# Last stage of a one-layer tower: first chunk prepared in four token parts, last result in two halves, each store behind the next integers, h1's load one step later

**Profiler page.** The page is one execution under the profiler, slowest core; times in us unless marked ns, Lnnn a source line. Parts: engine busy times, 40 slices in busy tenths (PEclk is TensorE's granted clock), DMA queues, the critical chain, the costliest instruction groups (busy, mean ns, idle before and its releaser), DMA issues. The chain is left out here.

```text
span 1693.6 us, 26388 instructions
## 1 busy us (share of the span) xinstructions
PE 1488.4 (88%) x8153; PEld 894.4 (53%) x8182; DVE 1369.8 (81%) x2123; ACT 1029.8 (61%) x1922; POOL 504.2 (30%) x332
## 2 busy tenths in 40 slices
PE   3699999999986799999999999887777883999998
PEld 1466666666665344444444444333333332888887
DVE  7899999999997777777777777799999996554444
ACT  5589999999996432222222222699999993333332
POOL 2588888888874000000000000122222331000000
PEclk9899999999998799999999999999999996999999
DMA  4023223233222233333333333488888743478886
GB/s 155 28 103 115 102 99 110 107 114 107 103 92 99 100 128 132 137 148 124 124 149 136 124 136 148 175 300 301 302 300 300 258 149 119 135 267 304 323 315 236
DMA packets 100441, 283.87 MB, mean 168 GB/s; under 512 B 18207, under 2 KB 36134, under 8 KB 100262
## 3 DMA queue, kind: packets, MB, share of 16 engines
q1 hardware_dynamic: 76462, 247.98, 40.7%
q0 software_dynamic: 6144, 16.79, 3.3%
q10 hardware_dynamic: 17784, 18.49, 3.2%
HBM read 143.90 MB, written 139.30 MB: 167 GB/s over the span
## 5 line engine op out<-in xcount | busy, mean ns | idle before, releaser
L902 PE MATMUL unit_ps<-x_parts,ffn 128*128 (+1 forms) x1152 | 438.5, 381 | 67.4 <-ACT hd_gate L1211 63.5
L903 PE MATMUL unit_ps<-x_parts,ffn 128*128 (+1 forms) x1152 | 437.5, 380 | 0.0
L904 PE MATMUL unit_ps<-x_parts,ffn 128*128 (+1 forms) x1152 | 437.4, 380 | 0.0
L1242 POOL TENSOR_SCALAR hd_sigq<-hd_sig 128x1024 uint16<-128x1024 f32 x96 | 100.3, 1044 | 768.6 <-ACT hd_sig L1215 546.0
L978 ACT ACTIVATE gu_up<-unit_ps 128x1024 f32<-128x1024 f32 x96 | 98.3, 1024 | 358.2 <-PE unit_ps L904 358.2
L902 PEld LDWEIGHTS unit_ps<-x_parts,ffn 128*128 128x128 f16 x1152 | 112.7, 98 | 238.3 <-ACT hd_gate L1211 84.0
L1381 PE MATMUL dn_ps<-down_weights,dn_hi 128*128 128x256 f16 x768 | 210.9, 275 | 13.0 <-DVE dn_lo L1396 12.8
L1382 PE MATMUL dn_ps<-down_weights,dn_hi 128*128 128x256 f16 x768 | 210.7, 274 | 0.0
L1383 PE MATMUL dn_ps<-down_weights,dn_lo 128*128 128x256 f16 x768 | 210.7, 274 | 0.0
L1359 ACT ACTIVATE dn_int<-x_parts,factor 128x3072 int16<-128x3072 f32 x32 | 91.3, 2855 | 180.0 <-DMA x_parts<-prod_scratch 61.0
L904 PEld LDWEIGHTS unit_ps<-x_parts,ffn 128*128 128x128 f16 x1152 | 112.9, 98 | 134.3 <-issue 1.1
(11 more groups left out here) (188 smaller groups left out, 2883.1 us busy)
## 6 DMA issues: line engine op xcount, KB each, us to landing
up_scratch<-gu_up SPq DMA_DIRECT2D x96, 512.0 KB, 2.6
prod_scratch<-hd_prod SPq DMA_DIRECT2D x72, 512.0 KB, 3.5
x_parts<-prod_scratch SPq DMA_DIRECT2D x24, 1536.0 KB, 8.9
bridge<-up_scratch SPq DMA_DIRECT2D x64, 512.0 KB, 4.8
h_scratch<-h SPq DMA_DIRECT2D x32, 512.0 KB, 2.6
x2t_scratch<-x2t SPq DMA_DIRECT2D x32, 512.0 KB, 2.7
bridge<-x2t_scratch SPq DMA_DIRECT2D x32, 512.0 KB, 3.9
hd_up_last<-up_scratch SPq DMA_DIRECT2D x32, 512.0 KB, 4.8
```

Source lines behind the costliest of these rows:

```text
L902: pe.matmul(ps[:, i * CH:(i + 1) * CH], wa, hi, start=(h == 0), stop=False)
L903: pe.matmul(ps[:, i * CH:(i + 1) * CH], wa, lo, start=False, stop=False)
L904: mm = pe.matmul(ps[:, i * CH:(i + 1) * CH], wb, hi, start=False, stop=(h == KH - 1))
```

**Starting point.**

| what | value |
|---|---|
| median of 3 runs | 1695.64 us (1695.27 to 1696.23) |
| the profiled execution's own time | 1695.35 us |
| its span | 1693.6 us |
| PE busy | 1488.4 us, 88% of the span |
| DVE busy | 1369.8 us, 81% |
| ACT busy | 1029.8 us, 61% |
| three passes of the last stage's matmuls, 768 each | 210.9, 210.7, 210.7 us |
| integers of the last stage (ACT), 32 | 91.3 us, 2855 ns each |
| HBM read and written | 143.90 and 139.30 MB |

**Task.**

```python
    def act_qdq(x):
        scale = jnp.maximum(jnp.max(jnp.abs(x)) / qmax, 1e-12)
        return jnp.clip(jnp.round(x / scale), -qmax - 1.0, qmax) * scale
    ...
        o = act_qdq(gate * up)
        return o @ lpbq_dequant(w_down).T
    ...
    h = h + _L0_attn_ref(_layernorm(h, axis=-1), ...)
    h = h + _L0_ffn_ref(_layernorm(h, axis=-1), ...)
```

**Change tried.**

- The first chunk's integers, high and low are made in four parts of 128 tokens, each with its own semaphore count, and PE starts each token tile's matmuls when its part is there.
- The last chunk's result and its store are done in two halves of 512 columns.
- ACT issues the store of chunk k-2 (before: of chunk k-1) after the integers of chunk k, so its list has the next integers ahead of a result's store.
- SyncE issues the load of h1 for chunk k-2 (before: k-1) after the load of the products of chunk k.

```diff
--- before.py
+++ after.py
@@ -1317,7 +1317,7 @@
         ps = [ctx.enter_context(nc.psum_tensor(f"dn_ps{i}", [P, TPC * H], F32)) for i in range(2)]
         prod_in = [sem(f"dn_prod_in{i}") for i in range(2)]
         res_in = [sem(f"dn_res_in{i}") for i in range(2)]
-        out_stored = [sem(f"out_stored{i}") for i in range(2)]
+        out_stored, last_stored = [sem(f"out_stored{i}") for i in range(2)], sem("last_stored")
         int_done, hi_done, lo_done, mm_done, res_done = (sem(f"dn_{x}_done") for x in ("int", "hi", "lo", "mm", "res"))
         OFFSETS, UNROLL, FIRST, LAST = (0, 1, 2), 2, (KEPT + 2) // 2, NC // 2
         block = ctx.enter_context(nc.Block())
@@ -1327,6 +1327,20 @@
 
         def source(p):
             return p + SENT if is_kept(p) else p - KEPT
+
+        def is_last(x):
+            return isinstance(x.c, int) and x.c == NC - 1
+
+        def quarters(x):
+            return range(TPC) if isinstance(x.c, int) and x.c == 0 else (None,)
+
+        def part(tile, i):
+            if i is None:
+                return tile
+            return tile.rearrange("p (k t) -> p k t", t=CH)[:, :, i * P:(i + 1) * P]
+
+        def parts_until(c):
+            return c + TPC - 1
 
         @block.sync
         def _(sp):
@@ -1334,46 +1348,58 @@
                 sp.dma_start(loaded(w, slot).rearrange("p (u t) -> p u t", u=UNITS),
                              dram.prod[p - KEPT].rearrange("u p t -> p u t")).then_inc(prod_in[slot], 16)
 
-            def step(l, q, m):
+            def step(l, m):
                 if l and not (isinstance(l.c, int) and l.c < KEPT + 2):
-                    wait(sp, int_done, l.c - 1)
+                    sp.wait_ge(int_done, parts_until(l.c - 1))
                     load(l.c, l.s2)
-                if q:
-                    wait(sp, out_stored[q.s2], 16 * q.half)
-                    sp.dma_start(res[:, q.s2, :], dram.h1[source(q.c)]).then_inc(res_in[q.s2], 16)
+                if m:
+                    wait(sp, out_stored[m.s2], 16 * m.half)
+                    sp.dma_start(res[:, m.s2, :], dram.h1[source(m.c)]).then_inc(res_in[m.s2], 16)
 
             for i in range(2):
                 load(KEPT + i, i)
-            run_steps(sp, step, OFFSETS, UNROLL, FIRST, LAST)
+            run_steps(sp, step, (0, 2), UNROLL, FIRST, LAST)
 
         @block.scalar
         def _(act):
-            def step(l, q, m):
+            def step(q, m):
                 if q:
                     if is_kept(q.c):
                         src = w.ints[:, q.c % 2, (q.c // 2) * UNITS * UW:(q.c // 2 + 1) * UNITS * UW]
                     else:
                         act.wait_ge(prod_in[q.s2], 16 * (q.half + 1 - KEPT // 2))
                         src = loaded(w, q.s2)
-                    wait(act, lo_done, q.c - 1)
-                    act.activation(oint[:, q.s2, :], src, ACT.Copy, scale=w.factor[:, O_INV:O_INV + 1])\
-                       .then_inc(int_done, 1)
+                    if not (isinstance(q.c, int) and q.c < 2):
+                        act.wait_ge(lo_done, parts_until(q.c - 1))
+                    for i in quarters(q):
+                        act.activation(part(oint[:, q.s2, :], i), part(src, i), ACT.Copy,
+                                       scale=w.factor[:, O_INV:O_INV + 1]).then_inc(int_done, 1)
                 if m:
-                    act.wait_ge(res_done, m.c + 1)
-                    act.dma_start(out[bass.ds(source(m.c) * CH, CH), :].rearrange("(i p) h -> p i h", p=P),
-                                  res[:, m.s2, :].rearrange("p (i h) -> p i h", h=H)).then_inc(out_stored[m.s2], 16)
-
-            run_steps(act, step, OFFSETS, UNROLL, FIRST, LAST)
-            for i in range(2):
-                act.wait_ge(out_stored[i], 16 * NC // 2)
+                    rows = out[bass.ds(source(m.c) * CH, CH), :].rearrange("(i p) h -> p i h", p=P)
+                    sums = res[:, m.s2, :].rearrange("p (i h) -> p i h", h=H)
+                    if is_last(m):
+                        for i in range(2):
+                            act.wait_ge(res_done, m.c + i + 1)
+                            act.dma_start(rows[:, 2 * i:2 * i + 2, :], sums[:, 2 * i:2 * i + 2, :]).then_inc(last_stored, 16)
+                    else:
+                        act.wait_ge(res_done, m.c + 1)
+                        act.dma_start(rows, sums).then_inc(out_stored[m.s2], 16)
+
+            run_steps(act, step, (1, 3), UNROLL, FIRST + 1, LAST)
+            act.wait_ge(out_stored[0], 16 * NC // 2)
+            act.wait_ge(out_stored[1], 16 * (NC // 2 - 1))
+            act.wait_ge(last_stored, 16 * 2)
 
         @block.tensor
         def _(pe):
             def step(l, q, m):
                 if m:
-                    pe.wait_ge(lo_done, m.c + 1)
+                    if not (isinstance(m.c, int) and m.c == 0):
+                        pe.wait_ge(lo_done, parts_until(m.c + 1))
                     wait(pe, res_done, m.c - 1)
                     for i in range(TPC):
+                        if isinstance(m.c, int) and m.c == 0:
+                            pe.wait_ge(lo_done, i + 1)
                         for k in range(KI):
                             hi, lo = (x[:, m.s2, k * CH + i * P:k * CH + (i + 1) * P] for x in (ohi, olo))
                             wa, wb = (w.ffn[2][:, part, k * H:(k + 1) * H] for part in range(2))
@@ -1381,7 +1407,8 @@
                             pe.matmul(dst, hi, wa, start=(k == 0), stop=False)
                             pe.matmul(dst, hi, wb, start=False, stop=False)
                             mm = pe.matmul(dst, lo, wa, start=False, stop=(k == KI - 1))
-                    mm.then_inc(mm_done, 1)
+                        if i == TPC - 1 or is_last(m) and i == 1:
+                            mm.then_inc(mm_done, 1)
 
             run_steps(pe, step, OFFSETS, UNROLL, FIRST, LAST)
 
@@ -1389,17 +1416,22 @@
         def _(dve):
             def step(l, q, m):
                 if q:
-                    dve.wait_ge(int_done, q.c + 1)
                     wait(dve, mm_done, q.c - 1)
-                    dve.tensor_copy(ohi[:, q.s2, :], oint[:, q.s2, :]).then_inc(hi_done, 1)
-                    dve.wait_ge(hi_done, q.c + 1)
-                    dve.tensor_tensor(olo[:, q.s2, :], oint[:, q.s2, :], ohi[:, q.s2, :], ALU.subtract)\
-                       .then_inc(lo_done, 1)
+                    for i in quarters(q):
+                        done = parts_until(q.c + 1) if i is None else i + 1
+                        dve.wait_ge(int_done, done)
+                        whole, high, low = (part(x[:, q.s2, :], i) for x in (oint, ohi, olo))
+                        dve.tensor_copy(high, whole).then_inc(hi_done, 1)
+                        dve.wait_ge(hi_done, done)
+                        dve.tensor_tensor(low, whole, high, ALU.subtract).then_inc(lo_done, 1)
                 if m:
-                    dve.wait_ge(mm_done, m.c + 1)
                     dve.wait_ge(res_in[m.s2], 16 * (m.half + 1))
-                    dve.scalar_tensor_tensor(out=res[:, m.s2, :], in0=ps[m.s2][:, :], scalar=w.factor[:, D_REAL:D_REAL + 1],
-                                             in1=res[:, m.s2, :], op0=ALU.mult, op1=ALU.add).then_inc(res_done, 1)
+                    for i in range(2 if is_last(m) else 1):
+                        cols = slice(2 * i * H, 2 * (i + 1) * H) if is_last(m) else slice(0, TPC * H)
+                        dve.wait_ge(mm_done, m.c + i + 1)
+                        dve.scalar_tensor_tensor(out=res[:, m.s2, cols], in0=ps[m.s2][:, cols],
+                                                 scalar=w.factor[:, D_REAL:D_REAL + 1], in1=res[:, m.s2, cols],
+                                                 op0=ALU.mult, op1=ALU.add).then_inc(res_done, 1)
 
             run_steps(dve, step, OFFSETS, UNROLL, FIRST, LAST)
```

**Effect.** Change in run time: -0.89%.

| | before | after |
|---|---|---|
| median | 1695.91 us (1695.27 to 1698.2) | 1681.48 us (1681.04 to 1682.69) |
| span of the profiled execution | 1693.6 us | 1680.1 us |
| its own time | 1695.35 us | 1681.86 us |

Each column has five executions; the three of before with the median of 1695.64 us are among them. The ratio is 0.9911, with a 95% interval of 0.99 to 0.9923: 13 to 17 us less. The medians differ by 14.4 us, and by the ratio it is 15.1.

What follows compares the result with a forecast made beforehand. In the last stage's steady part it took a loop through ACT's store as holding chunks above PE's 7.87 us, with DMA the limit left. 3.9 + 7.0 + 1.1 = 12.0 us off 1695.64 gave 1683.6 us, between 1681.3 and 1688.0.

Steps and rivals of the forecast that it cites:

- the steady part: Last stage's 23 later chunks, 8.24 us each against PE's 7.87: at most 8.5 us to return, 7.0 us taken.
- bunched transfers: Steady part's DMA, 2.62 MB per chunk at 333 GB/s: it fits, but bunching costs some of the 8.5 us; 7.0 taken.
- the compute ring: Later chunks: result, its store issued by ACT, next integers, hi and lo take 8.0 us, longer than PE's 7.87; the change opens it.
- the products' load behind a late store: Steady part: with the new orders a product load no longer stands behind so late a store; no separate size given.
- The start: Last stage's first chunk: in four parts, PE should start near 1421.6 instead of 1425.47, 3.9 us earlier.
- The tail: Last result and its 512 KB store: halves save about 0.6 and 0.5 us, 1.1 us together.
- The way to a slower end: h1's load lands after its matmuls, 23 results wait 0.6 us more each: 1705 us; any slower outcome was given 0.02.

**Why the prediction was partly wrong.**

The direction was right and the mechanism in the main; the size was too small. 12.0 us were forecast and 14.4 measured by the medians (15.1 by the ratio); 1681.48 us lies at the very edge of the forecast range, 1681.3 to 1688.0, and the ratio times the 1695.64 us of before gives 1680.6, outside it. Two terms make up the difference: the steady part, forecast at 7.0 us, gave 8.7, and a shorter stretch at half clock, which the forecast lacked, gave 1.45 in the trace. With the steady part at 8.7 alone the sum would have been 13.7 us and the time inside the range.

**The steady part: the step that failed.** Before the change each of the last 23 chunks took 8.24 us where PE alone needs 7.86. The prediction put the most that this could return at 8.5 us and then took 7.0, because DMA would have to move 333 GB/s, where a stretch before had moved 339 at a share of 0.94 of the engines, and "bunched transfers will cost some of it". They cost nothing: the changed kernel's trace shows 8.70 us less over these chunks, PE busy in 20.00 of every 20.00 us. With 256 KB more per chunk, at up to 386 GB/s and shares about 1.0 in single stretches, the kernel took 1681.3 us, the same time. A busy DMA share alone was no reason for a deduction. What counts is how late a transfer may land before PE lacks something: with the additional bytes this cost PE 0.12 us in the whole steady part.

The Trainium skill, DMA: Bandwidth & Descriptors, section Bandwidth, sets a fabric ceiling of 435 GB/s and reports 425 GB/s for one core moving 16 MB, while it calls about 358 GB/s the limit of a core for HBM transfers. The 386 GB/s of a 20 us stretch here stay under the first and pass the second. That section calls its own numbers those of a single core with the other core of the pair idle; no trace here shows that other core.

**Why the steady part gains: right, but more than one ring.** The prediction named the compute ring (result, store issue, integers, high and low, 8.0 us or more) first and the products' load behind a late store as an aside. They weigh alike: in the trace of the kernel before, the compute ring took 16.3 us for two chunks, and the ring that also goes through the store and the products' load 33.5 us for four. With the store's order alone the kernel gained nothing (1696.84 us against 1696.18 beside it): that edit closed a ring which the kernel before doesn't have, store, issue of h1's load, products' load, next store, and it held each chunk at 8.22 us. With h1's order alone it gained 2.4 us, held at 8.13 by the compute ring. With both it gained 8.8 us and ran at 7.86. This is the main cause of the measured outcome: of the 15.1 us by the ratio, 8.8 come from the two orders together.

**The start: right.** 3.9 us were forecast for PE's earlier start and the trace has 3.72; with the parts alone the kernel took 1692.47 us, 3.6 less.

**The clock: a term that the prediction lacked.** PE comes out of a pause and works its first matmuls at 1.2 GHz (granted clock 0.50), 0.21 us apart, then at 2.4 GHz, 0.11 us apart. The slow stretch was 5.9 us long before and 2.8 after; half of the difference is about the 1.45 us by which chunk 1's result comes sooner after PE's start. It was 2.8 us in both other profiles that have the parts and both new orders, and 5.5 to 5.9 us in all five that lack one of them (the kernel before, each order alone, both orders alone, the parts alone). The one with the parts alone had started PE within 0.04 us of one with the short stretch and done the same matmuls. So eight single profiles point to the change, but what would make it do this isn't shown, and whether the timed executions had the short stretch isn't known; the cause is left open. By the Trainium skill, TensorE: Matmul & The Clock Gate, section "What's actually happening", the point where the clock rises isn't tied to the kernel's start and differs from run to run. The pair with the same start, 5.9 and 2.8 us of slow stretch, agrees.

**The tail: right in the trace.** 1.1 us were forecast, and the trace has 1.29 from the last result to the end. With the last result whole the kernel took 1681.69 us against 1681.48, which can't resolve it; its trace has 4.69 us from the last result to the end against 3.47. The halves need h1 in time: in the kernel with the additional bytes both waited for its load, ran one right behind the other from 1676.40 on, and 4.2 us remained from there to the end.

**The way to a slower end** was that h1's load would land after its matmuls, at a price of 0.6 us for each of 23 results. It landed after them once in the profile of the changed kernel (chunk 0) and 12 times in that of the kernel with the last result whole, and PE waited for none of these. A late result delays only DVE's next high and low tiles, and PE meanwhile works a chunk of 7.86 us into the other PSUM tile. After a result DVE needs 1.28 + 0.96 + 1.76 us until those tiles are ready, so by these rows a result may be about 3.8 us late (an estimate) before PE stands still. With the additional bytes that room was just used up once, and PE lost its 0.12 us. The load's lateness was rightly foreseen and its price wrongly set.

**What to carry to other kernels.**

- Where a stage runs a few per cent slower than its busiest engine, look for every ring of waits of that length, and write down each one's sum and the number of chunks it spans. Here one of 8.15 us per chunk and one of 8.4 stood side by side, and the two edits gave 0 and 2.4 us alone and 8.8 together. Look also for the ring that an edit closes: the store's order alone made one of 8.22.
- Don't deduct for a high DMA share by itself. Ask how many us each transfer may be late before the engine that sets the pace stands still.
- A store that sits in an engine's list ahead of the next computation ties that computation to the result before it. Moved behind, it must not become what the next loads wait for: the loads' order has to move with it.

**What was not expected of the hardware.**

- A DMA that ACT issued didn't wait for the activation ahead of it in the list: with the store's order alone the integers began at 1566.68 us and ran 2.86 us, and the store behind them was issued at 1566.86. That took 2.9 us out of the DMA ring and made the store's order alone cost nothing, where 15 to 30 us more had been expected.
- The core's DMA engines moved 386 GB/s over 20 us of mixed loads and stores (1 KB rows of the output among them) without PE losing time, though the profile's share there read 1.02.
- The half-speed stretch at PE's start was 2.8 us or 5.9 us long in two executions that started PE within 0.04 us of each other, with the same matmuls.
- The median of a products' load of 1536 KB differed between profiles of nearly the same transfers (8.7 us in the changed kernel, 10.9 us with the last result whole), and PE's pace did not.
